# A four-block layer on eight cores: the first mixture's tiles turned and routed in pairs, its expert units at other places

**Trace summary.** One profiled execution on the slowest core, in us unless ns is written; L12 is line 12 of the kernel. 1 busy time (PEld: TensorE's weight loads), 2 busy tenths in 40 slices (PEclk: granted clock), 3 DMA queues, 4 the chain that ended last, 5 costly groups with the idle time before them and its releaser, 6 DMA issues. The chain is left out here.

```text
span 249.5 us, 3613 instructions; the slowest of 8 cores (245.6 to 249.5 us)
## 1 busy us (share of the span) xinstructions
PE 203.8 (82%) x1214; PEld 132.8 (53%) x1214; DVE 181.8 (73%) x430; ACT 118.2 (47%) x221; POOL 94.6 (38%) x137
## 2 busy tenths in 40 slices
PE   7469989864776778796899997794998999998981
PEld 6258676321211343432466554652787999974641
DVE  1256499999999989999769797649857648266542
ACT  7203699993676224441157432475671125033340
POOL 7033007755445426547964112217088300102011
PEclk9958999999557587999999999999599999999997
DMA  4869474420202020200000000000010100000000
GB/s 106 240 147 287 144 222 119 128 88 0 84 0 84 3 84 1 84 0 0 0 3 0 1 0 4 0 0 0 8 26 22 25 13 3 3 0 0 0 21 22
DMA packets 11420, 12.30 MB, mean 49 GB/s; under 512 B 3718, under 2 KB 9866, under 8 KB 11402
## 3 DMA queue, kind: packets, MB, share of 16 engines
q1 hardware_dynamic: 11402, 12.08, 16.2%
HBM read 11.25 MB, written 0.29 MB: 46 GB/s over the span
## 5 line engine op out<-in xcount | busy, mean ns | idle before, releaser
L911 POOL TENSOR_TENSOR shared_region<-shared_region,m_c_sb 128x512 f32<-128x512 f32 x32 | 40.5, 1266 | 20.1 <-DVE shared_region L1351 19.9
L1028 PE MATMUL m_yps<-shared_region,ident 128*128 128x512 f32 x64 | 40.9, 729 | 6.1 <-DVE m_y L1362 3.7
L1196 ACT ACTIVATE shared_region<-m_delta,m_a_neg 128x256 f32<-128x256 f32 x64 | 27.5, 496 | 14.0 <-DVE shared_region L1351 11.5
L1028 PEld LDWEIGHTS m_yps<-shared_region,ident 128*128 128x128 f32 x64 | 14.5, 231 | 11.4 <-issue 5.0
L656 DVE SCALAR_TENSOR_TENSOR f_acc<-f_s,f_gate,f_acc 128x256 f32<-128x256 f32 x30 | 14.7, 491 | 3.3 <-ACT f_s L532 2.1
L1018 PE MATMUL m_Bps<-m_bc,m_sel 96*128 96x512 bf16 x22 | 9.5, 438 | 8.9 <-DVE shared_region L1351 8.9
L1351 DVE TENSOR_TENSOR_SCAN shared_region<-shared_region,m_carry,m_Bps 128x256 f32<-128x256 f32 x22 | 15.9, 740 | 0.9
L907 POOL COPY m_carry<-shared_region 128x2 f32<-128x2 f32 x16 | 3.0, 185 | 31.7 <-DVE shared_region L1351 31.7
L1340 DVE TENSOR_TENSOR m_Bps<-m_u,m_Bps 128x512 f32<-128x512 f32 x22 | 14.9, 677 | 0.0
L1351 DVE TENSOR_TENSOR_SCAN shared_region<-shared_region,m_Bps 128x256 f32<-128x256 f32 x22 | 14.1, 674 | 0.8
L479 PE MATMUL m_front<-f_parts,f_zh 128*128 128x512 f16 x48 | 14.3, 379 | 0.4 <-ACT f_s L532 0.4
(11 more groups left out here) (400 smaller groups left out, 512.6 us busy)
## 6 DMA issues: line engine op xcount, KB each, us to landing
m_c_sb<-m_c_rows SPq DMA_DIRECT2D x8, 512.0 KB, 3.8
split_whole<-in_L_ffn_expert_w SPq DMA_DIRECT2D x8, 256.0 KB, 8.0
s_w_in<-in_L_attn_b_W_in SPq DMA_DIRECT2D x2, 656.0 KB, 7.0
m_w_conv<-in_L_attn_a_conv_w SPq DMA_DIRECT2D x1, 1024.0 KB, 9.6
x_res<-in_L_attn_a_x SPq DMA_DIRECT2D x2, 256.0 KB, 7.2
m_w_in<-in_L_attn_a_in_proj_w SPq DMA_DIRECT2D x1, 512.0 KB, 6.7
s_w_out<-in_L_attn_b_W_out SPq DMA_DIRECT2D x1, 512.0 KB, 9.7
shared_region<-s_y SPq DMA_DIRECT2D x32, 16.0 KB, 1.8
```

The costliest lines, as they stand in the source:

```text
L911: nc.gpsimd.tensor_tensor(hc[:, step % NHC], hs[:, step % NHS], bc_mid(c_sb[:, quad % 2, n % NCQ, :], KD), ALU.mult).then_inc(s_hc, 1)
L1028: nc.tensor.matmul(yps[:].rearrange("p k t -> p (k t)"), ident[:], hc[:, step % NHC].rearrange("p k t -> p (k t)"), start=(n == 0), stop=( ...
L1196: ins = nc.scalar.activation(dA[:, step % NDA, m, :], delta[:, h, m, :], ACT.Exp, scale=a_neg[:, m, n:n + 1])
```

**Old kernel.**

| what | value |
|---|---|
| time before | 249.85 us, median of 3 (249.27 to 250.04) |
| profiled execution, its own time | 252.14 us |
| its span on the slowest core | 249.5 us |
| spans of the eight cores | 245.6 to 249.5 us |
| TensorE busy | 203.8 us (82%) |
| VectorE busy | 181.8 us (73%) |
| ScalarE busy | 118.2 us (47%) |
| GpSimd busy | 94.6 us (38%) |
| mean granted TensorE clock, slowest core | 0.910 |

**Computes.**

```python
def _L0_ffn_ref(x, router_w, router_b, expert_w, expert_b, proj_w, proj_b, norm_w):
    logits = jnp.einsum('bsd,de->bse', x, router_w) + router_b
    topk_vals, topk_idx = jax.lax.top_k(logits, TOP_K)          # TOP_K = 2 of E = 8
    topk_w = jax.nn.softmax(topk_vals, axis=-1)
    full_w = jnp.sum(jax.nn.one_hot(topk_idx, E, dtype=x.dtype) * topk_w[..., None], axis=-2)
    xf = x.reshape(-1, D)
    h = jnp.einsum('td,edf->etf', xf, expert_w) + expert_b[:, None, :]
    expert_out = jax.nn.silu(h)
    combined = jnp.einsum('etf,te->tf', expert_out, full_w.reshape(-1, E)).reshape(B, S, D)
    out = jnp.einsum('bsd,df->bsf', combined, proj_w) + proj_b
    y = x + out
    rms = jnp.sqrt(jnp.mean(y * y, axis=-1, keepdims=True) + EPS)
    return norm_w * (y / rms)

x = L0_attn_a_x                                                 # (4, 512, 256) f32
x = x + _L0_attn_a_ref(_layernorm(x), ...)                      # Mamba block: convolution, scan over 16 states
x = x + _L0_ffn_ref(_layernorm(x), ...)                         # first mixture of experts
x = x + _L0_attn_b_ref(_layernorm(x), ...)                      # chunked state-space block
x = x + _L0_ffn_ref(_layernorm(x), ...)                         # second mixture, the same weights
```

**Patch.** Tiles 0 and 1 of the first mixture, and then tiles 2 and 3, are transposed, copied, routed and weighed in single instructions of twice the width (n=2); the PSUM bank of the transpositions holds two tiles. Tiles 0 and 1 are normalised one scan step earlier. Six of their eight expert units stand in the second scan, in place of three; the two others stand behind the output projection. Behind it both mixings of this pair come before the router of tiles 2 and 3, whose expert units follow each other. ScalarE scales the state-space weights (`high_ssd`) in the scan; VectorE makes both their low parts (`low_ssd`) ahead of the sum of tile 2. GpSimd's clearing of constants is split around the layer-norm scales.

```diff
--- before.py
+++ after.py
@@ -398,7 +398,8 @@
 
 
 
-        self.turned = turn_bank[:, 0:KD * P]
+        self.turned = turn_bank[:].rearrange("p (q k t) -> p q k t", q=2, k=KD)
+        self.logits = turn_bank[:, 0:2 * self.E].rearrange("p (q e) -> p q e", q=2)
         self.mixed = {i: bank[:, 0:KD * P] for i, bank in mix_banks.items()}
         self.ops = out_bank[:, 0:D]
         self.h_banks = h_banks
...
 
+    def together(self, i, n):
+
+        return slice(i % 2, i % 2 + n)
+
     def diagonals(self, pool, i):
...
 
-    def turn_z(self, pe, i):
+    def turn_z(self, pe, i, n=1):
         nc = self.nc
-        pe.wait_ge(self.s_z, i + 1)
-        for k in range(KD):
-            mm = nc.tensor.transpose(self.turned[:, k * P:(k + 1) * P], self.z[:, i % NT, k * P:(k + 1) * P], self.ident[:])
-        mm.then_inc(self.s_zt, 1)
-
-    def router(self, pe, i):
-        nc, q = self.nc, i % 2
-        pe.wait_ge(self.s_zT, i + 1)
+        pe.wait_ge(self.s_z, i + n)
+        for tile in range(i, i + n):
+            for k in range(KD):
+                mm = nc.tensor.transpose(self.turned[:, tile % 2, k, :], self.z[:, tile % NT, k * P:(k + 1) * P],
+                                         self.ident[:])
+        mm.then_inc(self.s_zt, n)
+
+    def router(self, pe, i, n=1):
+        nc = self.nc
+        pe.wait_ge(self.s_zT, i + n)
         if i == 0:
             pe.wait_ge(self.s_const, 7)
             pe.wait_ge(self.weights.router, 16)
-        rps = self.turned[:, 0:self.E]
-        for k in range(KD):
-            nc.tensor.matmul(rps, self.zT[:, q, k, :], self.weights.w_r[:, k, :], start=(k == 0), stop=False)
-        nc.tensor.matmul(rps, self.ones[:], self.bias.parts[:, self.bias.RB:], start=False, stop=True).then_inc(self.s_r, 1)
-
-    def ring(self, unit):
-        return 2 if unit < self.n_few else len(self.h_banks)
+        for q in range(i % 2, i % 2 + n):
+            rps = self.logits[:, q, :]
+            for k in range(KD):
+                nc.tensor.matmul(rps, self.zT[:, q, k, :], self.weights.w_r[:, k, :], start=(k == 0), stop=False)
+            mm = nc.tensor.matmul(rps, self.ones[:], self.bias.parts[:, self.bias.RB:], start=False, stop=True)
+        mm.then_inc(self.s_r, n)
+
+    def bank_no(self, unit):
+        n = 2 if unit < self.n_few else len(self.h_banks)
+        return len(self.h_banks) - n + unit % n
 
     def h_bank(self, unit):
-        n = self.ring(unit)
-        return self.h_banks[len(self.h_banks) - n + unit % n]
+        return self.h_banks[self.bank_no(unit)]
+
+    def last_in_bank(self, unit):
+        return max((u for u in range(unit) if self.bank_no(u) == self.bank_no(unit)), default=-1)
 
     def experts(self, pe, i, j):
 
         nc, q = self.nc, i % 2
         unit = self.NJ * i + j
-        wait_if(pe, self.s_s, unit - self.ring(unit) + 1)
+        wait_if(pe, self.s_s, self.last_in_bank(unit) + 1)
         if j == 0:
             pe.wait_ge(self.s_zl, i + 1)
         if i == 0:
...
 
-    def take_zT(self, act, i):
-        nc, q = self.nc, i % 2
-        act.wait_ge(self.s_zt, i + 1)
-        wait_if(act, self.s_h, self.NJ * (i - 1))
-        turned = self.turned.rearrange("p (k t) -> p k t", k=KD)
-        nc.scalar.activation(self.zh[:, q], turned, ACT.Copy, scale=self.scale.Z_UP)
-        nc.scalar.activation(self.zT[:, q], turned, ACT.Copy).then_inc(self.s_zT, 1)
+    def take_zT(self, act, i, n=1):
+        nc, at = self.nc, self.together(i, n)
+        act.wait_ge(self.s_zt, i + n)
+        wait_if(act, self.s_h, self.NJ * (i + n - 2))
+        nc.scalar.activation(self.zh[:, at], self.turned[:, at], ACT.Copy, scale=self.scale.Z_UP)
+        nc.scalar.activation(self.zT[:, at], self.turned[:, at], ACT.Copy).then_inc(self.s_zT, n)
 
     def tanh(self, act, i):
         nc, q = self.nc, i % 2
@@ -546,6 +557,7 @@
         if i == 0:
             act.wait_ge(self.s_const, 7)
         wait_if(act, self.s_rr, i - 1)
+        wait_if(act, self.s_ss, i)
         self.nc.scalar.activation(self.sq[:], self.y[:, q, :], ACT.Square, scale=D ** -0.5,
                                   accum_out=self.ss[:, q:q + 1]).then_inc(self.s_ss, 1)
 
...
+    def compare(self, dve, i, n=1):
+        nc, at, E = self.nc, self.together(i, n), self.E
+        other = self.lg[:, at].unsqueeze(2).to_broadcast([P, n, E, E])
+        own = bc_last(self.lg[:, at], E)
+        dve.wait_ge(self.s_lg, i + n)
+        nc.vector.tensor_tensor(self.above[:, at], other, own, ALU.is_lt)
+        self.routing(dve).mark(nc.vector.tensor_tensor(self.equal[:, at], other, own, ALU.is_equal))
+
...
+    def pick_two(self, dve, i, n=1):
...
+        for q in range(i % 2, i % 2 + n):
+            self.nc.vector.scalar_tensor_tensor(self.picked[:, q], self.rank[:, q, :], 2.0, self.lg[:, q, :], ALU.is_lt,
+                                                ALU.mult, accum_out=self.mid[:, q:q + 1]).then_inc(self.s_mid, 1)
...
+    def route(self, dve, i, n=1):
+        self.take_logits(dve, i, n)
+        self.compare(dve, i, n)
+        self.find_ties(dve, i, n)
+        self.add_ties(dve, i, n)
+        self.rank_logits(dve, i, n)
+        self.pick_two(dve, i, n)
...
+    def weigh(self, dve, i, n=1):
+        self.softmax(dve, i, n)
+        self.drop_rest(dve, i, n)
...
@@ -925,20 +943,20 @@
                     split.take_root(pool)
             for n in range(NS):
                 read_out(1, n)
-                if n == 5:
+                if n == 4:
                     ffn.scales(pool, 0)
-                if n == 13:
-                    ffn.diagonals(pool, 0)
+            ffn.diagonals(pool, 0)
             ffn.diagonals(pool, 1)
 
             pool.wait_ge(s_scan, 2 * NS)
             pool.wait_ge(s_hcu, 2 * NS)
-            const.clear(pool)
+            const.clear_first(pool)
             ffn.scales(pool, 1)
+            const.clear_rest(pool)
             const.select(pool)
             ffn.rms(pool, 0)
+            ffn.rms(pool, 1)
             ffn.diagonals(pool, 2)
-            ffn.rms(pool, 1)
             ffn.diagonals(pool, 3)
             ffn.rms(pool, 2)
 
@@ -1100,11 +1118,11 @@
                     pe.wait_ge(ffn.s_y, i)
                 ffn.mix(pe, i)
 
-            def turn_z(i):
+            def turn_pair(i):
 
                 wait_if(pe, ffn.s_lg, i)
                 pe.wait_ge(s_xs, 2 * KD)
-                ffn.turn_z(pe, i)
+                ffn.turn_z(pe, i, 2)
 
             def experts(i, j):
                 if i == 2 and j == 0:
@@ -1112,35 +1130,27 @@
                     pe.wait_ge(s_scan, 2 * NS)
                 ffn.experts(pe, i, j)
 
-            ffn_pieces = {3: lambda: out_proj(0), 7: lambda: turn_z(0),
-                          8: lambda: (pe.wait_ge(bias.placed, 96), ffn.router(pe, 0)),
-                          9: lambda: (pe.wait_ge(split.s_step, 4), turn_z(1)),
-                          10: lambda: (experts(0, 0), ffn.router(pe, 1)), 11: lambda: experts(0, 1),
-                          13: lambda: experts(0, 2)}
+            ffn_pieces = {3: lambda: out_proj(0), 6: lambda: (pe.wait_ge(split.s_step, 4), turn_pair(0)),
+                          8: lambda: (pe.wait_ge(bias.placed, 96), ffn.router(pe, 0, 2)),
+                          9: lambda: experts(0, 0), 10: lambda: experts(0, 1), 12: lambda: experts(0, 2),
+                          13: lambda: experts(0, 3), 14: lambda: experts(1, 0), 15: lambda: experts(1, 1)}
             for n in range(NS):
                 step_of_scan(1, n)
                 if n in ffn_pieces:
                     ffn_pieces[n]()
             accumulate(2 * NS - 2)
             accumulate(2 * NS - 1)
-            experts(0, 3)
             out_proj(1)
-            experts(1, 0)
+            experts(1, 2)
+            experts(1, 3)
             mix(0)
-            experts(1, 1)
-            turn_z(2)
+            turn_pair(2)
             ffn.project(pe, 0)
-            experts(1, 2)
-            ffn.router(pe, 2)
-            experts(1, 3)
-            experts(2, 0)
-            turn_z(3)
             mix(1)
-            experts(2, 1)
             ffn.project(pe, 1)
-            ffn.router(pe, 3)
-            experts(2, 2)
-            experts(2, 3)
+            ffn.router(pe, 2, 2)
+            for j in range(ffn.NJ):
+                experts(2, j)
             experts(3, 0)
             mix(2)
             experts(3, 1)
@@ -1224,8 +1234,10 @@
                 if n in pieces:
                     pieces[n]()
             pieces = {0: lambda: split.high(act, 2), 1: lambda: split.high(act, 3), 2: lambda: ssd.rates(act),
-                      7: lambda: ffn.take_zT(act, 0), 10: lambda: ffn.take_zT(act, 1), 12: lambda: (ffn.tanh(act, 0), ffn.silu(act, 0, 0), ffn.silu(act, 0, 1)),
-                      15: lambda: ffn.tanh(act, 1)}
+                      3: lambda: split.high_ssd(act, 0), 4: lambda: split.high_ssd(act, 1),
```

(127 more changed lines are left out.)

**After the run.** New time over old: 1.0272, so slower.

| what | before | after |
|---|---|---|
| time, median | 249.94 us (4 runs) | 257.65 us (4 runs) |
| ratio to before | 1 | 1.0272, 95% interval 1.0225 to 1.032 |
| profiled execution, its own time | 252.14 us | 256.91 us |
| its span on the slowest core | 249.5 us | 254.6 us |
| start of the second scan to the first statistics of the state-space block, median of eight cores | 78.0 us | 84.2 us |

The account below looks back on a forecast made before the run. VectorE was taken to bound the second scan, then TensorE and VectorE in turns; the summed chain put tile 2's mixing near 143.8 us, 0.5 us earlier than before. Forecast 249.4 us, 80% between 247.4 and 252.2.

Parts of the forecast that it names:

- normalising 0.7: First term behind the second scan: VectorE normalises tiles 2 and 3 in 0.7 us, starting from 125.7 us.
- the chain that leads to the mixing of tile 2: Behind the scan: from normalising at 125.7 us, through routing near 133.0 and VectorE's sum at 143.7, to the mixing near 143.8.
- The forecast that rested on it: Tile 1's gate, 1.27 us, moves into the scan; output projection and normalising of tiles 2 and 3 come about 1.2 us earlier.
- The other side: Ahead of tile 2's mixing: TensorE idles about 3.3 us, the clock halves, work behind loses some 2.9 us, for 252.2 us.
- The gain of 0.5 us: End of this part: the mixing of tile 2 near 143.8 us in place of 144.34, only 0.5 us earlier.
- The chain from the normalised tiles to the logits: Behind the normalising: sum of tile 1 2.6 us, its mixing, copy and projection 3.0, router pair 1.0; routing starts near 133.0.
- VectorE's queue: From routing to tile 2's mixing: paired routing 1.9 us, gates 0.4, two finishes 2.3, two low parts 3.1, sum 3.0.
- this queue gives the gain back: Ahead of tile 2's mixing: most of the gain goes back to VectorE; TensorE, done with expert units near 140.5 us, idles.

**Why the prediction was wrong.**

The prediction was 249.4 us, between 247.4 and 252.2; the kernel took 257.65 us, 2.7% more than before (ratio 1.0272). The main cause of the loss is the clearing of constants by GpSimd. The change splits it, so that three memsets, 4.2 us back to back and the longest of them 3.50 us for 128x4096 elements, start as VectorE normalises tiles 2 and 3. One of the two normalising instructions then takes 4.28 us in place of 0.39, the pair 4.65 in place of 0.75. With the clearing put back ahead of the normalising and all else of the change kept, the kernel took 251.97 us (1.0086 of before), which lies within the predicted range; with the split alone added to the kernel before, it took 254.15 us (1.017).

- **The step that failed: "normalising 0.7".** The prediction added up the chain that leads to the mixing of tile 2. It took the normalising of tiles 2 and 3 at the price it had before and gave the split of the clearing no term, and no reason for that. GpSimd's own work was off the path; its hold on VectorE was not. Where the memsets stood before, VectorE ran sums of experts and an addition under them, and those were not held up (three sums in 1.58 us under the memsets put back).
- **What is held up depends on the form.** Written with a second input from SBUF (scalar_tensor_tensor), the same normalising took 0.88 us under the same memsets, and the kernel 252.82 us (1.0111); as a tensor_scalar it waited. So it is not a general slowing of VectorE under a long write. The Trainium skill, on the page "SBUF — State Buffer", section "Who interferes with whom", says that VectorE and GpSimd share a pair of ports under an exclusive lock; that an instruction in a two-port mode, which a tensor_scalar can enter, contends with GpSimd, and the later of the two waits for the whole instruction of the other; and that an instruction with two SBUF inputs contends only with a GpSimd instruction that reads SBUF. The traces agree with both halves of that: 4.28 us for the one form and 0.88 us for a pair of the other under memsets, which only write. They also show the tensor_scalar waiting for three memsets in a row, not for one. That it was in a two-port mode is no row of a trace.
- **The gate that was taken out of the path** (the small product of rank and weights that gives tile 1 its gates: 1.27 us behind the scan in the kernel before, 0.15 us within the scan after) looks like a hold-up of the second kind: it has two SBUF inputs, and GpSimd's read-out of the last scan step, 1.26 us and reading SBUF, started at 117.09 us, the gate at 117.11. The other gates of that kernel have a median of 0.17 us. No run separates this cause. The forecast that rested on it was right: on the profiled cores the normalising began 51.7 us behind the scan's start before and 50.6 after, 1.1 us earlier where 1.2 was expected.
- **The other side came true as well.** The prediction named the risk that TensorE idles 3.3 us ahead of the mixing of tile 2 and that the granted clock then halves, at a cost of 2.9 us, but left it out of its sum. TensorE idled 3.38 us, and on seven of eight cores the stretch to the next mixing took 9.9 to 10.0 us instead of 8.28: the price was 1.7 us, not 2.9. With the clearing put back and 2.62 us of unused matmuls in that idle time the kernel took 250.20 us, 1.8 us less than without them. The blocked normalising drew on the clock too: in the changed kernel the 3.36 us that TensorE waited for it lowered the clock on three cores, and with the split alone in the kernel before a wait of 2.95 us lowered it on six, which made the way from the start of the second scan to the first statistics of the next block 1.1 to 1.5 us longer there than on the two others.
- **The gain of 0.5 us that the prediction saw left in the mixing of tile 2 was not there.** Without the memsets under the normalising and without the fall of the clock the kernel stands at the time of before (ratio 1.0012, 0.9982 to 1.0042), and the way from the second scan to the next block's first statistics is 0.6 us longer (78.6 against 78.0, medians of the cores). The chain from the normalised tiles to the logits was counted at 6.6 us and took 7.4 with the clearing put back; some 0.4 us of that is the mixing of tile 1 waiting for VectorE to add the input of tile 0, since the projection and the mixings share one PSUM bank. VectorE's queue behind it was sized well, 10.7 us forecast and 10.9 measured from the logits to the mixing of tile 2. That is 0.8 us more in the chain, 0.2 in the queue and 0.1 at the start, which turns the 0.5 us forecast into that loss of 0.6.
- **That this queue gives the gain back** was right. With the clearing put back, moving only the second low part of the state-space weights (a VectorE instruction of 1.6 us) behind the sum of tile 2 gave 249.26 us (0.9946 of before), 2.7 us less than with it ahead (3.5 by the ratios): 1.5 us of queue, and the fall of the clock, 1.7 us where it happens, that the shorter idle time, 1.89 us, no longer brings.

**What to carry to other kernels.**

When an instruction of GpSimd is moved, list what VectorE executes at its new place and in which form: memsets that had cost nothing under two-input sums held a tensor_scalar until the last of them had ended. Work taken off a busy TensorE turns into idle time if the engine it waits for has as much to do as before; count what that idle time does to the granted clock as part of the change, and move what is not needed yet behind the instruction that TensorE waits for.

**What the runs showed of the hardware that was not expected.**

- A GpSimd memset of 128x4096 f32 lasts 3.50 us. A 128x256 tensor_scalar of VectorE that met three memsets back to back, 4.22 us in all, took 4.28 us in place of 0.39; it was not let in between them.
- One idle time of TensorE can lower the granted clock on some cores of a program and leave it on the others. In the kernel before with the split clearing 2.95 us lowered it on six of eight cores; in the changed kernel 3.36 us lowered it on three, and 3.38 to 3.41 us later on seven; with the clearing put back 3.38 to 3.41 us lowered it on six. 3.72 us lowered it on all eight, 0.95 and 1.89 us on none.
- A 128x128 f32 matmul of the identity is two instructions in the trace, and 24 of them took 5.5 us where 3.0 had been reckoned.
